# The second layer's preparation made inside the first layer, its expert rows in four buffers with a semaphore for each tile

### Which function is being tuned?

```python
x = L0_attn_x
xn = _layernorm(x, axis=-1)
x = x + _L0_attn_ref(xn, ...) + _L0_ffn_ref(xn, ...)
xn = _layernorm(x, axis=-1)
x = x + _L1_attn_ref(xn, ...) + _L1_ffn_ref(xn, ...)
return x
```

```python
sel = jnp.take_along_axis(exp_out, topi[..., None], axis=2)
fused = jnp.sum(w[..., None] * sel, axis=2)
```

### Which lines change?

The preparation of the second layer is no phase any more: its instructions are appended to the engines' programs of the first layer, and its tiles lie in the first layer's K, V, XT and Q once these are no longer read. GpSimd clears the second attention's V tiles there, and fetches the rows of pair 0 once all expert outputs are stored. The places of the exponentials and of the turned attention blocks are earlier, all eight of the latter inside the loop. The output bias `b2r` is loaded in 128 instead of 512 columns and multiplied in 32-row parts. The second attention has four pairs of row buffers and a semaphore for each tile of a pair.

```diff
-        layer0(nc, io, x_d, X, XN, ident, identb, PA, topw, slot, slot_x, slot_y, NT, NS, E, F, TOP)
...
-        prepare1(nc, io, const, wT, dT, ident, identb, PA, HD)
-        attention1(nc, const, X, XN, ident, identb, PA, NT, (slot, topw, slot_y, TOP))
+        layer0(nc, io, x_d, X, XN, ident, identb, PA, topw, slot, slot_x, slot_y, NT, NS, E, F, TOP, (XT, Q, K, V),
+               (kept, const, wT, dT, V1, rows1, got1), HD)
+        attention1(nc, const, X, XN, ident, identb, PA, NT, (slot, topw, slot_y, TOP), (V1, rows1, got1))
...
-    DENSE_AT = 36
-    ATT_AT = (38, 47, 66, 85, 105, 124)
-    EXP_AT = (8, 22, 42, 61, 80, 100, 119, 138)
+    DENSE_AT = 33
+    ATT_AT = (35, 41, 58, 76, 94, 112, 130, 138)
+    PREP_AT = 141
+    EXP_AT = (6, 23, 41, 59, 77, 95, 112, 124)
...
         @block.sync
+            sp.wait_ge(s_ready, NQ)
+            sp.dma_start(const.wqkv[:], io["L1_attn_W_qkv"]).then_inc(c_in, 16)
...
+            sp.dma_start(d_in[:], io["L1_ffn_w_down"]).then_inc(f_in, 16)
             for i in range(NS - BEHIND, NS):
                 store_y(i, got.pop(i))
...
         @block.gpsimd
+            pool.wait_ge(s_ready, NQ)
+            nc.gpsimd.memset(g_in[:, :, IC - 1], 0.0).then_inc(f_clear, 1)
...
+            pool.wait_ge(att_ready, NQ)
+            for v in V1:
+                nc.gpsimd.memset(v, 0.0).then_inc(v_clear, 1)
+            pool.wait_ge(v_clear, len(V1))
+            pool.wait_ge(att_turned, NQ)
+            for g in range(4):
+                pool.wait_ge(stored[g], NS // 8 * 32)
+            for t in range(2):
+                for k in range(TOP):
+                    nc.gpsimd.indirect_dma_start(
+                        out=rows1[0][t][k], out_offset=None, in_=slot_y,
...
         @block.tensor
+            def bias_out(h):
+                for n in range(4):
+                    for a in range(4):
+                        lanes = slice(32 * a, 32 * a + 32)
+                        nc.tensor.matmul(PA[:, OUT[h][a], n * D:(n + 1) * D], wdT[lanes, 4 * h + n], b2r[lanes],
+                                         start=(n == 0), stop=False, skip_group_check=True, tile_position=(32 * a, 0))
...
+                if j == PREP_AT:
+                    pe.wait_ge(attT_kept, NQ)
+                    pe.wait_ge(masks_made, 4)
...
+                    pe.wait_ge(rep_ready, 1)
+                    pe.wait_ge(masks_kept, 2)
+                    nc.tensor.matmul(PA[:, 6, D:2 * D], bv_rep[:], const.wout[:], start=True, stop=True).then_inc(row_made, 1)
             pe.wait_ge(w_in, 32)
             pe.wait_ge(b2_in, 16)
             pe.wait_ge(hid_ready, NS)
             pe.wait_ge(y_ready, NPAIR)
+            pe.wait_ge(f_ready, AHEAD + 2)
...
+            last.then_inc(f_turned, 1)
+            bias_out(0)
+            for a in range(4):
+                project_out(0, a)
+            pe.wait_ge(row_kept, 1)
+            pe.wait_ge(f_kept, AHEAD + 4)
+            bias_out(1)
+            for a in range(4):
+                project_out(1, a)
...
 def attention1(...)
             def gather(b):
-                wait(pool, summed, 2 * (b - 1))
+                wait(pool, summed, 2 * (b - 3))
...
-                            out=rows[b % 2][t][k][:], out_offset=None, in_=slot_y,
+                            out=rows[b % 4][t][k][:], out_offset=None, in_=slot_y,
...
-                        ).then_inc(got[b % 2], 16)
+                        ).then_inc(got[b % 4][t], 16)
...
-            gather(0)
             gather(1)
+            gather(2)
+            gather(3)
             for b in range(NB):
                 add_row(2 * b)
                 add_row(2 * b + 1)
-                if b + 2 < NB:
-                    gather(b + 2)
+                if b + 4 < NB:
+                    gather(b + 4)
...
-                    dve.wait_ge(got[b % 2], 16 * 2 * TOP * (b // 2 + 1))
+                    dve.wait_ge(got[b % 4][t], 16 * TOP * (b // 4 + 1))
...
-            for p in range(5):
-                nc.vector.memset(V[p][:], 0.0).then_inc(clear, 1)
```

More of the change, by code:

```diff
@@ new lines, in build @@
+        XT, Q = sb("XT", [P, T + 2 * SEG]), sb("Q", [P, SEG, D])
+        K, V = sb("K", [P, ROWS, D]), sb("V", [P, D, ROWS])
+        kept = Region(K[:].rearrange("p r d -> p (r d)")[:, 16 * D:])
+        const = AttentionConstants(kept)
+        I = io["L1_ffn_w_gate"].shape[0]
+        wT = kept("wT", [P, 2, I])
+        dT = kept("dT", [P, -(-I // P), D])
+        cleared = Region(V[:].rearrange("p d r -> p (d r)")), Region(XT[:])
+        V1 = [cleared[p // 3](f"V{p}", [P, 3, 4, 16, HD]) for p in range(5)]
@@ new lines, in build @@
+        at_queries = Region(Q[:].rearrange("p q d -> p (q d)"))
+        rows1 = [[[at_queries(f"rows{p}{t}{k}", [P, D]) for k in range(TOP)] for t in range(2)] for p in range(4)]
+        got1 = [[nc.alloc_semaphore(f"got{p}{t}") for t in range(2)] for p in range(4)]
+        layer0(nc, io, x_d, X, XN, ident, identb, PA, topw, slot, slot_x, slot_y, NT, NS, E, F, TOP, (XT, Q, K, V),
+               (kept, const, wT, dT, V1, rows1, got1), HD)
+        attention1(nc, const, X, XN, ident, identb, PA, NT, (slot, topw, slot_y, TOP), (V1, rows1, got1))
@@ new lines, in build, with __init__, __call__ @@
+        ffn2(nc, wT, dT, X, XN, out_d, ident, PA, NT)
+class Region:
+    def __init__(self, flat):
+        self.flat, self.at = flat, 0
+    def __call__(self, name, shape, dt=FP32):
+        n = 1
+        for s in shape[1:]:
+            n *= s
+        words = n if dt == FP32 else n // 2
+        piece = self.flat[:, self.at:self.at + words]
+        assert self.at + words <= self.flat.shape[1], name
+        self.at += words
+        if dt != FP32:
+            piece = piece.bitcast(dt)
+        if len(shape) == 2:
+            return piece
+        names = "abcd"[:len(shape) - 1]
+        return piece.rearrange("p (" + " ".join(names) + ") -> p " + " ".join(names),
+                               **{k: s for k, s in zip(names[1:], shape[2:])})
@@ L133, in wait, with layer0 @@
             self.eng.wait_ge(self.sem, count)
-def layer0(nc, io, x_d, X, XN, ident, identb, PA, topw, slot, slot_x, slot_y, NT, NS, E, F, TOP):
+def layer0(nc, io, x_d, X, XN, ident, identb, PA, topw, slot, slot_x, slot_y, NT, NS, E, F, TOP, held, later, HD1):
     D, T = P, NT * P
@@ L162, in layer0 @@
         sem = lambda n: new_sem("z_" + n, False)
[L163 to L166, removed]
+        XT, Q, K, V = held
+        kept, const, wT, dT, V1, rows1, got1 = later
+        I = io["L1_ffn_w_gate"].shape[0]
+        IC = -(-I // P)
+        LASTC = I - (IC - 1) * P
+        N1, N2 = 2 * IC * D // 16, I // 16
+        G = 2 * D // HD1
+        g_in, d_in = kept("g_in", [P, 2, IC, D]), kept("d_in", [P, I])
+        wmean, bmean = kept("wmean", [P, G, 1]), kept("bmean", [P, G, 1])
+        bv, bv_rep, bout = kept("bv", [P, 1]), kept("bv_rep", [P, P]), kept("bout", [P, D])
         S = [sb(f"S{h}", [P, QC, H, W]) for h in range(2)]
@@ L183, in layer0 @@
         flat = XN[:].rearrange("p t d -> p (t d)")
+        work = Region(flat)
+        fq = [work(n, [P, N1 + N2]) for n in ("amax", "scale", "inv")] + [work(n, [P, N1 + N2, 16]) for n in ("grid", "cst")]
         prod = [flat[:, 0:2 * W * D], XT[:, 0:2 * W * D]]
@@ L239, in layer0 @@
         stored = [sem(f"stored{g}") for g in range(4)]
+        mask_own, masks_made, masks_turned, c_in = sem("mask_own"), sem("masks_made"), sem("masks_turned"), sem("c_in")
+        c_own, rep_ready, row_made, row_kept = sem("c_own"), sem("rep_ready"), sem("row_made"), sem("row_kept")
+        f_clear, f_in, masks_kept, v_clear = sem("f_clear"), sem("f_in"), sem("masks_kept"), sem("v_clear")
+        f_own, f_ready, f_turned, f_kept = (new_sem("z_" + n) for n in ("f_own", "f_ready", "f_turned", "f_kept"))
         nc.all_engine_barrier()
@@ L302, in _ @@
                                      x_d[q * CH * P:(q + 1) * CH * P].rearrange("(t p) d -> p t d", p=P)).then_inc(x_back, 16)
+            sp.wait_ge(s_ready, NQ)
+            sp.dma_start(const.wqkv[:], io["L1_attn_W_qkv"]).then_inc(c_in, 16)
+            sp.dma_start(const.wout[:], io["L1_attn_W_out"]).then_inc(c_in, 16)
+            sp.dma_start(const.bias[:], io["L1_attn_b_qkv"][0:2 * D].partition_broadcast(P)).then_inc(c_in, 16)
+            sp.dma_start(bout[:], io["L1_attn_b_out"].partition_broadcast(P)).then_inc(c_in, 16)
+            sp.dma_start(const.cols[:], io["qk_cols"]).then_inc(c_in, 16)
+            sp.dma_start(bv[:], io["bv_col"]).then_inc(c_in, 16)
+            sp.wait_ge(f_clear, 1)
+            for n, w in enumerate(("w_gate", "w_up")):
+                part = io["L1_ffn_" + w]
+                sp.dma_start(g_in[:, n, 0:IC - 1], part[0:(IC - 1) * P].rearrange("(c p) d -> p c d", p=P)).then_inc(f_in, 16)
+                sp.dma_start(g_in[0:LASTC, n, IC - 1], part[(IC - 1) * P:I]).then_inc(f_in, 16)
+            sp.dma_start(d_in[:], io["L1_ffn_w_down"]).then_inc(f_in, 16)
             for i in range(NS - BEHIND, NS):
```

(99 more changed lines are left out.)

128 lines of the change are left out of this document (14 added, 114 removed).

### What does the profiler show before the change?

How to read it: one execution, slowest core, us unless ns; L and a number is a source line. 1 busy time by engine, 2 the same in 40 slices (tenths; PEclk the granted TensorE clock), 3 DMA queues, 4 the chain that set the end, 5 groups by cost and what they waited for, 6 DMA issues and landing times. The chain is left out here.

```text
span 948.9 us, 27850 instructions
## 1 busy us (share of the span) xinstructions
PE 755.8 (80%) x9153; PEld 611.0 (64%) x9153; DVE 774.6 (82%) x1374; ACT 536.8 (57%) x1605; POOL 338.0 (36%) x349
## 2 busy tenths in 40 slices
PE   3997899799989699972034999999999984676675
PEld 3776899699989698972012666666666552464454
DVE  6679999999999988275455799899997645999995
ACT  3265786767777567810123577777777642333442
POOL 4048888888870000000655454546430000000000
PEclk9998999999999899986555899999999997989996
DMA  9915678577867765501111111111100000000000
GB/s 309 369 31 164 198 226 254 158 230 217 227 205 214 220 186 166 158 18 42 42 34 37 31 41 28 42 29 42 31 25 3 4 3 0 12 17 12 18 17 17
DMA packets 90556, 96.72 MB, mean 102 GB/s; under 512 B 12658, under 2 KB 63410, under 8 KB 90418
## 3 DMA queue, kind: packets, MB, share of 16 engines
q1 hardware_dynamic: 62354, 41.97, 14.5%
q10 hardware_dynamic: 19872, 36.18, 13.3%
q0 software_dynamic: 8192, 16.79, 5.7%
HBM read 65.54 MB, written 29.36 MB: 100 GB/s over the span
## 5 line engine op out<-in xcount | busy, mean ns | idle before, releaser
L352 POOL DMA_INDIRECT slot_x<-X,slot x128 | 188.3, 1471 | 78.5 <-DVEq L766 39.8
L629 ACT ACTIVATE z_hid<-banks,z_b1T 128x128 f32<-128x128 f32 x576 | 165.3, 376 | 32.3 <-PE banks L491 14.8
L502 PE MATMUL banks<-z_w2T,z_hid 128*128 x1152 | 157.1, 280 | 10.0 <-ACT z_hid L629 9.5
L491 PE MATMUL banks<-z_xT,z_w1s 128*128 128x128 f32 x1152 | 156.6, 280 | 0.0
L502 PEld LDWEIGHTS banks<-z_w2T,z_hid 128*128 128x128 f32 x1152 | 142.8, 195 | 12.9 <-issue 12.2
L491 PEld LDWEIGHTS banks<-z_xT,z_w1s 128*128 128x128 f32 x1152 | 144.6, 197 | 0.0
L1114 POOL DMA_INDIRECT a_rows<-slot_y,slot x128 | 121.9, 952 | 56.0 <-issue 35.7
L1333 DVE TENSOR_REDUCE a_mx<-banks 128x4 f32<-128x512 f32 x128 | 79.5, 683 | 30.1 <-PE banks L1147 29.2
L1286 ACT ACTIVATE a_PT<-banks 128x512 f32<-128x512 f32 x128 | 66.1, 602 | 20.4 <-PE banks L1167 20.3
L1278 ACT ACTIVATE a_ln<-a_mv,a_eps 128x33 f32<-128x33 f32 x36 | 11.6, 323 | 100.9 <-DVEq L1398 100.9
L1367 DVE SCALAR_TENSOR_TENSOR X<-a_rows,topw,X 128x128 f32<-128x128 f32 x128 | 45.0, 352 | 25.8 <-DMA a_rows<-slot_y,slot 23.2
(11 more groups left out here) (271 smaller groups left out, 1737.0 us busy)
## 6 DMA issues: line engine op xcount, KB each, us to landing
z_w1s<-in_w1T ACTq DMA_DIRECT2D x138, 256.0 KB
slot_x<-z_yo SPq DMA_DIRECT2D x18, 512.0 KB, 8.4
z_xin<-slot_x SPq DMA_DIRECT2D x144, 64.0 KB
slot_y<-z_yo SPq DMA_DIRECT2D x144, 64.0 KB
z_w2T<-in_w2T SPq DMA_DIRECT2D x4, 1024.0 KB, 13.4
XN<-in_L_attn_x SPq DMA_DIRECT2D x4, 512.0 KB, 5.9
slot_x<-X,slot POOLq DMA_INDIRECT x128
X<-in_L_attn_x SPq DMA_DIRECT2D x4, 512.0 KB, 8.3
```

Of the source, the lines that this page charges most:

```text
L352: nc.gpsimd.indirect_dma_start(out=slot_x, out_offset=bass.IndirectOffsetOnAxis(ap=slot[:, t, k:k + 1].bitcast(U32), axis=0), in_=X[:, t], ...
L491: last = nc.tensor.matmul(PA[:, UP[j % len(UP)], f * P:(f + 1) * P], w1s[:, j % NWB, f * P:(f + 1) * P], xT[:, j // 2 % 3, (j % 2) * P:(j ...
L502: last = nc.tensor.matmul(PA[:, 3 + u % 2, (j % 2) * D:(j % 2 + 1) * D], hid[:, j % NHID, f * P:(f + 1) * P], w2T[:, bass.ds(e, 1), f * D: ...
L629: last = nc.scalar.activation(hid[:, j % NHID, f * P:(f + 1) * P], PA[:, UP[j % len(UP)], f * P:(f + 1) * P], ACT.Gelu, bias=b1T[:, bass.d ...
```

### How long did it take before?

| what | value |
|---|---|
| median of 3 runs | 949.53 us (948.54 to 950.96) |
| the profiled execution's own time | 950.57 us |
| its span | 948.9 us |
| PE (TensorE matmul) busy | 755.8 us, 80% |
| DVE (VectorE) busy | 774.6 us, 82% |
| ACT (ScalarE) busy | 536.8 us, 57% |
| POOL (GpSimd) busy | 338.0 us, 36% |

### What was predicted before the run?

It took TensorE's experts and the work behind them to bound the first layer, then GpSimd's gathers; the first maximum at 464 instead of 513.4 us gave 949.5 - 49.5 = 900 us, range 886 to 915 us.

### Did it help?

The kernel now needs 2.8% less time.

The kernel takes 923.31 us (median of 4 runs, 919.23 to 923.86) against 949.03 us before: 0.9721 of the time, 95% interval 0.9692 to 0.9750. It is faster, as forecast, but by 26 us where 49.5 us were forecast, and it lies above the range of 886 to 915 us. A point of the table is the end of its instruction for the first three rows and the start for the next two.

The account below looks back on a forecast made before the run.

Parts of the forecast that it names:

- The direction: Whole kernel: faster, chance 0.96, with the separate preparation (about 19 us with its barriers) gone from the path between the layers.
- The start of the second attention: Second layer: starts near 426 us with pair 0 fetched, tile 7 there near 458 us, first maximum at 464 us.
- One reason: Second attention's gathers: GpSimd, at 10 us for a pair, no longer waits for sums between the first four pairs.
- The tail: From the second attention's first maximum to the end: time goes by TensorE and VectorE, work left alone, 435.5 us.
- the end of the experts: First layer, TensorE: leaves the experts at 407.5 us, plus about 2 us for two more attention turns and the masks.
- the work behind the experts: First layer's end, TensorE: transposes 2 us, biases in 32 rows and projections about 11 us; last addition near 424 us.
- the overlap: First layer's end: the preparation, some 12 us of VectorE work, and the weights' fetch run beside the last experts.
- one sentence on the other side: First layer: TensorE's queue stands at inserted pieces, experts shift, GpSimd's clearings slow VectorE; ends at 956 us; slower 0.02.
- The end of the first layer's attention: First layer, VectorE: with the exponentials earlier, the attention ends near 391 us, 26 us sooner.

### Why was the prediction right and wrong?

**The direction, and what carries it: right.** The prediction had the separate preparation phase and its barriers, and the fetch of the first expert rows, taken off the path between the layers. This is the main cause of the measured gain: from the last addition of the first layer to the first sum of expert rows it took 35.1 us before (430.9 to 466.0) and takes 4.4 us now (445.1 to 449.5), 30.6 us less. That is read from the two traces; the phase was not put back by itself. Bringing the exponentials forward alone, in the kernel before, gave only 1.5 us (948.00 for 949.55).

**The start of the second attention: right in mechanism, and in the sum by luck.** From the last addition to the first maximum 40 us were forecast (424 to 464) and 39.4 us measured (445.1 to 484.5), as two misses cancel. The second attention was to start 2 us behind the last addition, and its first gather started 4.4 us behind it. From there the prediction gave 38 us, 32 us until the last tile needed (tile 7) has its rows and 5.5 us from its sum to the first maximum; the trace has 34.9 us, 31.4 us until that sum starts (480.94 us) and 3.5 us behind it. The pace is the gathers, 24 of them at 1.25 us, as forecast. With V, the second attention's tiles of values, cleared again on VectorE, 8 us of work, the kernel took 924.07 us instead of 923.31 and the stretch grew by 3 us, so the gathers set most of it and VectorE little. Moving the clearings to GpSimd was thus worth 3 us at most once the phase was gone. One reason was off in size: the prediction had four pairs of buffers free GpSimd from waiting for sums, but with the gathers held back to two pairs the kernel took 925.42 us, 2 us more. The rest is from the pair fetched early and the semaphore for each tile, by elimination; with the latter GpSimd's wait of 3.1 to 3.5 us for the second tile of each pair is gone from the trace, and pairs follow each other in 10.8 us instead of 14.1.

**The tail: right.** 435.5 us before and 433.0 us after the first maximum.

**The step that failed: the end of the experts.** The prediction read that TensorE leaves the experts at 407.5 us, added 2 us for two more turned blocks and the masks and 13 us for the work behind the experts, and set the last addition at 424 us (its terms come to 422.5; the other 1.5 us have no term). It ended at 445.1 us, because the experts ended at 431.1 us. This miss of 21 us is the whole error at the first maximum (484.5 us for 464). The step that failed is the overlap: it priced the new pieces by TensorE's own work, 2 us, and the moved ones at nothing, and left out how long ScalarE would be away from the experts at each place. Its one sentence on the other side has an in-order queue that stands at the inserted pieces, with a chance of 0.02 for slower, but it is TensorE's queue there, held by VectorE and the late loads. In the trace TensorE has no idle time ahead of any of the eight turns; the queue that stood was ScalarE's, 32.5 us at the eight copies.

**Why the experts were late.** The new places put the copy of a turned attention block ahead of an exponential in ScalarE's queue, at the same expert or one expert before it, five times. ScalarE waits 4.45 us for the turn and then needs 3.65 us for the exponential and its two table loads. TensorE is three experts ahead at most, stands twice (1.00 and 4.12 us in the block looked at), and runs at 1.2 GHz behind it (1.91 us for eight passes that take 1.06 us otherwise). With the five blocks moved five experts further, nothing else, the kernel took 911.13 us instead of 923.31. With the exponential taken ahead of the copy instead, each pair at one expert, it took 912.14 us. With the same nearness put into the kernel before it took 967.32 us instead of 949.55. So 12 us of the time (10 us at the end of the experts, 421.05 for 431.12) are shown to come from nearness in one queue and from its order.

The Trainium skill has this in "PSUM — Partial Sum Buffer", section "Engine vs sequencer instructions": the queues of ScalarE, VectorE and GpSimd are strictly first in, first out. The trace agrees: no expert passes the copy that waits 4.45 us, though the next expert's products ended at 223.10 us and its activation started at 226.95 us.

**What remains of the 24 us at the end of the experts.** With the exponentials alone earlier in the kernel before, the experts ended 2.8 us later (409.8 for 407.0 us) and the whole took 948.00 us: a small cost, but also hardly a gain from an attention that starts its last block 16 us sooner, since TensorE's work behind the experts is the next bound. The masks and the bias product inside the loop cost 2 to 3 us: from the end of expert 141 to the end of the last one it took 2.7 us before, and 5.7 and 4.8 us in the two variants of the changed kernel, with the blocks apart and with the exponential first. That is already the 2 us given for these and the two more turned blocks together. With the 10 us from above about 8 us are left. The traces put most of them on the turned blocks: TensorE stands 2.07 us behind a block turned at an odd-numbered expert and 1.1 to 1.4 us behind one at an even one, besides its own work of 0.60 us, and the copy of a pair's turned inputs is ScalarE's work at even experts only. Over all turned blocks that makes 14.1 us with the blocks apart (eight blocks, five at odd experts) against 8.2 us before (six blocks in the loop, three at odd experts, one of them with no idle time behind it). These 6 us are read from the traces; no run moved a block by one expert alone. The last 2 us stay open.

**The end of the first layer's attention: a second miss, without weight.** It was forecast at 391 us and came at 407.8 us, since its last exponential hangs on the late experts (the values start at 387.9 us); with the blocks apart it ended at 397.7 us, still 7 us late. The experts ended behind it in either case and set the time.

**Right in the sum: behind the experts.** Transposes, biases in 32-row parts and projections were put at 13 us, and TensorE took 12.6 us (431.78 to 444.36).

### What carries over to other kernels?

Before moving pieces within a loop that feeds several engines, add up for each place how long one in-order queue is away from the loop's own work, waits included, and hold that against the lead of the engine it feeds. A wait and a long piece next to each other cost more than both apart; taking the long piece first lets part of the wait pass beside it, which gave back 11.2 us here against 12.2 us for setting them apart. And once a phase is overlapped with another one, the other one's end is the new bound: what delays it is paid in full (here the experts ended 10.1 us sooner with the blocks apart, and the first maximum came 9.8 us sooner).

### What did the runs show of the hardware?

The sum of an engine's waits did not say what they cost. Between 80 and 320 us the changed kernel had a granted clock of 0.93; with the blocks apart nearly the same sum of TensorE's waits for ScalarE's copies of the turned inputs (z_xT), up to 420 us (20.4 us for 23.5, the longest 2.1 for 5.9) came with 0.97, and 1805 matmul entries went through in that stretch instead of 1707. From 80 us to the end of the experts TensorE was busy for 297.98 us instead of 303.33, for the same work (2492 and 2490 entries): about half of the 10 us by which the experts ended sooner is busy time, the rest is idle time. The clock was not needed for the gain: with the exponential first it was 0.94, TensorE was busy for 300.19 us, and the experts ended 10.6 us sooner.

A change of the activation table costs what the load shows here: 1.28 us, the exponential's 1.06 us and again 1.28 us fill 228.39 to 232.04 us with 0.03 us between them. The Trainium skill, "ScalarE: Activation LUTs", section "What ACT_TABLE_LOAD costs", puts a switch at 1283 ns for the load and 1380 ns more to drain. The first agrees with the trace; the second is not seen as time ahead of these loads, where the gap is 0.29 us.

Bias products in 32-row parts went through at three times the rate by count: 32 passes took 1.17 us in the changed kernel (its second half of the biases, at 439.41 us) where 56 passes of full height took 6.49 us before, 0.037 against 0.116 us each.
